# Wait order ahead of an instruction: the operand's wait before the buffer's, and the second score buffer awaited at its first matmul

### Which function is being tuned?

```python
def heads(q, k, v, gamma):                    # 8 heads of 8 rows, scores 256 x 256 for each
    s = einsum('bhdq,bhdl->bhql', q, k) / sqrt(8)
    return gamma * einsum('bhql,bhdl->bhdq', softmax(s), v)

x = x + heads(layernorm(x), ctx, ctx, gamma)
x = x + top4_of_16_experts(layernorm(x)) + shared_expert(layernorm(x))   # SwiGLU, 256 -> 128 -> 256
x = x + Wo @ (z - mha(Wq @ z, Wk @ ctx, Wv @ ctx))                        # z = layernorm(x), 8 heads of 32 columns
x = x + bitlinear_swiglu(layernorm(x))        # ternary weights, 8-bit activations, 256 -> 704 -> 256
```

### Which lines change?

No instruction that computes is added, removed or moved. Only semaphore waits change their order. Where a step waits for its operand and for its PSUM buffer, the operand's wait now comes first and the buffer's second (stages O, K, M, G, R, C and D on TensorE, and like pairs on VectorE and ScalarE). In the H and X steps the two buffer waits no longer stand together ahead of the eight matmuls: the first buffer's wait stands ahead of the first matmul, the second's ahead of the third, the first that writes that buffer. In C 7 the second half of the operand is awaited at the third group of matmuls, and in the last unit's D 24 and D 25 the first half's wait comes ahead of the buffer's. 

```diff
--- before.py
+++ after.py
@@ -590,8 +590,8 @@
         def _(act):
             def operand_rows(_, k):
                 if k == 0:
+                    act.wait_ge(rows_ready[1].sem, 1)
                     act.wait_ge(move_ready.sem, 1)
-                    act.wait_ge(rows_ready[1].sem, 1)
                     act.activation(kaug[0].rearrange("p (v s) l -> p v s l", v=2),
                                    score_buffer(0, "O", k)[:, :, :].rearrange("p v (s l) -> p v s l", s=2),
                                    ACT.Identity, bias=max_ones[:, 0:1]).then_inc(moved[1].sem, 1)
@@ -608,15 +608,17 @@
                 if k not in (2, 3):
                     return
                 side = 3 - k
+                if side == 1:
+                    act.wait_ge(c_in[u].sem, 16)
+                else:
+                    act.wait_ge(xn_ready.sem, xn_ready.at(u))
                 if u == 1:
                     act.wait_ge(rows_ready[side].sem, 1)
                 if u > 1:
                     act.wait_ge(rows_out[side].sem, rows_out[side].at(u - 2, 1))
                 if side == 1:
-                    act.wait_ge(c_in[u].sem, 16)
                     act.copy(xs[:, 1, 0, :], cx[u][:, :]).then_inc(ch_ready.sem, 1)
                 else:
-                    act.wait_ge(xn_ready.sem, xn_ready.at(u))
                     act.copy(xs[:, 0, 0, :], xn[:, :]).then_inc(xh_ready.sem, 1)
 
             def early_rows(u, k):
@@ -855,9 +857,9 @@
 
             def head_slot(u, k):
                 s, g0 = k // 2, 2 * (k % 2)
+                dve.wait_ge(s1_ready.sem, s1_ready.at(u, k))
                 if k == 0 and u > 0:
                     dve.wait_ge(mhl_ready.sem, mhl_ready.at(u - 1))
-                dve.wait_ge(s1_ready.sem, s1_ready.at(u, k))
                 dst = mneg[:, :, :].rearrange("p c (g s) -> p g c s", g=4)[:, g0:g0 + 2, :, s]
                 dve.tensor_reduce(dst, score_buffer(u, "H", k)[:, :, :].rearrange("p v (c l) -> p v c l", c=2),
                                   AX.X, ALU.max, negate=True).then_inc(s1_read.sem, 1)
@@ -1092,8 +1094,8 @@
                     out_scaled[u] = chain.mark(dve.tensor_scalar(column(1, u, 6), column(1, u, 4), ROOT / 127.0,
                                                                  wmean[:, 2:3], ALU.mult, ALU.mult))
                 if k == 25:
+                    dve.wait_ge(dn_ready.sem, dn_ready.at(u))
                     dve.wait_ge(chain.sem, out_scaled[u])
-                    dve.wait_ge(dn_ready.sem, dn_ready.at(u))
                     dve.scalar_tensor_tensor(xr[u][:, :], score_buffer(u, "D", 25)[:, 0, 0:L], column(1, u, 6),
                                              xr[u][:, :], ALU.mult, ALU.add).then_inc(xo_ready.sem, 1)
 
@@ -1150,9 +1152,9 @@
 
             def operand_rows(_, k):
                 side = 1 - k
+                pe.wait_ge(low_ready[side].sem, low_ready[side].at(0))
                 dst = score_turn(0, "O", k)
                 pe.wait_ge(move_ready.sem, 1)
-                pe.wait_ge(low_ready[side].sem, low_ready[side].at(0))
                 for s in range(4):
                     for j in range(2):
                         ins = pe.matmul(dst[:, s // 2, s % 2 * L:(s % 2 + 1) * L], move[:, side, j, s, :],
@@ -1160,25 +1162,27 @@
                 ins.then_inc(rows_ready[side].sem, 1)
 
             def values_in(u, k):
+                pe.wait_ge(c_in[u].sem, 16)
                 dst = score_turn(u, "K", k)[:, 0, :]
                 if u == 0:
                     pe.wait_ge(pool_constants.sem, IDENT_READY)
-                pe.wait_ge(c_in[u].sem, 16)
                 for c in range(2):
                     ins = pe.transpose(dst[:, c * P:(c + 1) * P], cx[u][:, c * P:(c + 1) * P], ident[:, :])
                 ins.then_inc(vt_ready.sem, 1)
 
             def head_scores(u, k):
                 s = k // 2
-                dst = [score_turn(u, "H", k + i) for i in range(2)]
                 if k == 0:
                     if u == 0:
                         for side in range(2):
                             pe.wait_ge(moved[side].sem, 1)
                     else:
                         pe.wait_ge(aug_in[u % 2].sem, aug_in[u % 2].at((u - 1) // 2, 3))
+                dst = [None, None]
                 for c in range(2):
                     for i in range(2):
+                        if c == 0:
+                            dst[i] = score_turn(u, "H", k + i)
                         for v in range(2):
                             r = slice(64 * i + 32 * v, 64 * i + 32 * v + 24)
                             ins = pe.matmul(dst[i][:, v, c * L:(c + 1) * L], qaug[u % 2][r, s, c * P:(c + 1) * P],
@@ -1187,8 +1191,8 @@
                             ins.then_inc(s1_ready.sem, 1)
 
             def maxima(u, k):
+                pe.wait_ge(mhl_ready.sem, mhl_ready.at(u))
                 dst = score_turn(u, "M", k)
-                pe.wait_ge(mhl_ready.sem, mhl_ready.at(u))
                 for c in range(2):
                     if u == 0:
                         ins = pe.transpose(dst[:, 0, c * P:(c + 1) * P],
@@ -1200,14 +1204,16 @@
 
             def transposed_scores(u, k):
                 s = k // 2
-                dst = [score_turn(u, "X", k + i) for i in range(2)]
                 if k == 0 and u == 0:
                     pe.wait_ge(mt_copied.sem, mt_copied.at(0))
                     pe.wait_ge(pick_ready.sem, 1)
                 if k == 0 and u > 0:
                     pe.wait_ge(max_in.sem, max_in.at(u - 1, 1))
+                dst = [None, None]
                 for c in range(2):
                     for i in range(2):
+                        if c == 0:
+                            dst[i] = score_turn(u, "X", k + i)
                         for v in range(2):
                             at = 64 * i + 32 * v
                             r = slice(at, at + (24 if u == 0 else 26))
@@ -1241,10 +1247,10 @@
                 ins.then_inc(pv_done.sem, 1)
 
             def quotient_rows(u, k):
+                pe.wait_ge(od_copied.sem, od_copied.at(u))
                 dst = score_turn(u, "G", k)[:, 0, :]
                 if u == 0:
                     pe.wait_ge(dve_constants.sem, TAKE_READY)
-                pe.wait_ge(od_copied.sem, od_copied.at(u))
                 for kind in range(2):
                     for half in range(2):
                         ins = pe.matmul(dst[:, kind * L:(kind + 1) * L],
@@ -1254,31 +1260,31 @@
 
             def router(u, k):
                 if k == 1:
+                    pe.wait_ge(y_ready.sem, y_ready.at(u))
                     dst = score_turn(u, "R", k)
-                    pe.wait_ge(y_ready.sem, y_ready.at(u))
                     for c in range(2):
                         ins = pe.transpose(dst[:, 0, c * P:(c + 1) * P], y[:, c * P:(c + 1) * P], ident[:, :])
                     ins.then_inc(yt_ready.sem, 1)
                 if k == 3:
+                    pe.wait_ge(yt_copied.sem, yt_copied.at(u))
                     dst = score_turn(u, "R", k)
                     if u == 0:
                         pe.wait_ge(const_in.sem, const_in.at(0, 2))
-                    pe.wait_ge(yt_copied.sem, yt_copied.at(u))
                     for c in range(2):
                         ins = pe.matmul(dst[:, 0, 0:NE], yT[:, c, :], gw[:, c, :], start=(c == 0), stop=(c == 1))
                     ins.then_inc(logits_ready.sem, 1)
 
             def expert(u, n):
                 m = u * NG + n
+                if n == 0:
+                    pe.wait_ge(ytl_ready.sem, ytl_ready.at(u))
+                if m >= 2:
+                    pe.wait_ge(ht_copied.sem, ht_copied.at(0, m - 2))
                 if u == 0:
                     pe.wait_ge(split_l.sem, n + 1)
                 if RING and m in (0, 1) and last_in_score[2] is not None:
                     for sem, value in score_read(*last_in_score[2]):
                         pe.wait_ge(sem, value)
-                if m >= 2:
-                    pe.wait_ge(ht_copied.sem, ht_copied.at(0, m - 2))
-                if n == 0:
-                    pe.wait_ge(ytl_ready.sem, ytl_ready.at(u))
                 width = (group_at[n + 1] - group_at[n]) // 2
                 parts = [(c, a, b) for c in range(2)
                          for a, b in ((wgu_h, yT_h[u % 2]), (wgu_l, yT_h[u % 2]), (wgu_h, yT_l[u % 2]))]
@@ -1322,16 +1328,16 @@
                                         proj[:, 1, :], start=True, stop=True)
                     ins.then_inc(kv_ready.sem, 1)
                 if k == 3:
+                    pe.wait_ge(z_ready.sem, z_ready.at(u))
                     dst = score_turn(u, "C", 3)
-                    pe.wait_ge(z_ready.sem, z_ready.at(u))
                     for c in range(2):
                         ins = pe.matmul(dst[:, 0, c * P:(c + 1) * P], z[p][:, c * P:(c + 1) * P], proj[:, 0, :],
                                         start=True, stop=True)
                     ins.then_inc(q_ready.sem, 1)
                 if k == 4:
```

(36 more changed lines are left out.)

### Where does the old version spend its time?

The page is one execution under the profiler, slowest core; times in us unless marked ns, Lnnn a source line. Parts: engine busy times, 40 slices in busy tenths (PEclk is TensorE's granted clock), DMA queues, the critical chain, the costliest instruction groups (busy, mean ns, idle before and its releaser), DMA issues.

```text
span 222.6 us, 3967 instructions; the slowest of 8 cores (219.6 to 222.6 us)
## 1 busy us (share of the span) xinstructions
PE 193.4 (87%) x1384; PEld 138.6 (62%) x1384; DVE 164.4 (74%) x450; ACT 111.4 (50%) x232; POOL 38.4 (17%) x43
## 2 busy tenths in 40 slices
PE   1768699966899999979989999999999999977784
PEld 0645574454657765646767777666867777854562
DVE  4896940299884996487899996624788779999873
ACT  3556458731778138666652345845542433533341
POOL 7428744580000000020000100000000010110100
PEclk9965555699679999999999999999999999999999
DMA  6999999568500002250100000001000000000001
GB/s 116 253 286 324 271 245 201 162 141 264 178 27 0 0 0 82 58 133 8 42 0 1 0 9 0 1 3 30 18 3 0 1 0 4 0 0 24 0 27 47
DMA packets 10139, 16.46 MB, mean 74 GB/s; under 512 B 2024, under 2 KB 7560, under 8 KB 9864
## 3 DMA queue, kind: packets, MB, share of 16 engines
q1 hardware_dynamic: 8856, 14.64, 23.8%
q10 hardware_dynamic: 1264, 1.57, 3.1%
HBM read 12.44 MB, written 2.88 MB: 69 GB/s over the span
## 4 chain that ended last, share of the span: by engine, by line
PE 50%; DVE 27%; issue 5%; DMA 5%; SPq 5%; ACT 5%; POOL 1%; ACTq 0%; DVEq 0%
PE GU L1287 15%; DVE mneg L862 9%; PE Y L1307 8%; PE OD L1238 6%; SPq L524 4%; DVE taken L894 3%; PE S L1214 3%; PE GU L1295 2%; DMA proj<-in_w_proj 2%; PE GU L1319 2%; DVE work L955 2%; DMA taken<-od_sb 2%; PE OD L1136 2%; PE S L1391 2%; ACT kmask L725 1%
## 5 line engine op out<-in xcount | busy, mean ns | idle before, releaser
L1287 PE MATMUL GU<-wgu_h,yT_split 128*128 128x512 f32 (+1 forms) x144 | 53.2, 418 | 0.3
L1307 PE MATMUL Y<-wd,work 128*128 128x256 f32 x136 | 35.1, 385 | 0.1
L862 DVE TENSOR_REDUCE mneg<-S 128x4 f32<-128x1024 f32 x27 | 32.1, 1219 | 2.4 <-PE S L1184 2.3
L1287 PEld LDWEIGHTS GU<-wgu_h,yT_split 128*128 128x128 f32 x144 | 27.6, 196 | 9.7 <-issue 2.4
L645 ACT ACTIVATE E<-S 128x1024 f32<-128x1024 f32 x30 | 29.7, 1026 | 7.5 <-PE S L1214 5.3
L1287 PE MATMUL GU<-wgu_l,yT_split 128*128 128x512 f32 (+1 forms) x72 | 28.3, 393 | 0.0
L1307 PEld LDWEIGHTS Y<-wd,work 128*128 128x128 f32 x136 | 23.9, 191 | 4.1 <-issue 0.8
L682 ACT ACTIVATE work<-GU 128x256 f32<-128x256 f32 (+1 forms) x36 | 13.4, 373 | 24.2 <-PE GU L1287 24.2
L939 DVE SCALAR_TENSOR_TENSOR work<-work,GU 128x256 f32<-128x256 f32 (+1 forms) x36 | 14.5, 402 | 12.6 <-ACT work L682 12.5
L691 ACT COPY work<-GU 128x256 f32<-128x256 f32 (+1 forms) x36 | 12.9, 362 | 21.1 <-PE GU L1295 20.7
L569 POOL TENSOR_TENSOR wgu_l<-late,wgu_h 128x1024 fp32r<-128x1024 f32 (+1 forms) x9 | 19.9, 2238 | 10.4 <-ACT wgu_h L605 10.4
(11 more groups left out here) (206 smaller groups left out, 327.3 us busy)
## 6 DMA issues: line engine op xcount, KB each, us to landing
late<-in_w_gu SPq DMA_DIRECT2D x8, 512.0 KB, 7.1
wd<-in_w_d SPq DMA_DIRECT2D x1, 2176.0 KB, 12.6
aug<-rows SPq DMA_DIRECT2D x8, 192.0 KB
late<-in_w SPq DMA_DIRECT2D x1, 1408.0 KB, 7.9
rows<-xs SPq DMA_DIRECT2D x4, 256.0 KB, 5.2
aug<-rows ACTq DMA_DIRECT2D x4, 192.0 KB
taken<-od_sb SPq DMA_DIRECT2D x24, 32.0 KB, 1.9
late<-in_w SPq DMA_DIRECT2D x1, 640.0 KB, 7.5
```

Source lines behind the costliest of these rows:

```text
L862: dve.tensor_reduce(dst, score_buffer(u, "H", k)[:, :, :].rearrange("p v (c l) -> p v c l", c=2), AX.X, ALU.max, negate=True).then_inc(s1_ ...
L1287: ins = pe.matmul(GU[m % 2][:, 0:width], b[:, c, :], a[:, at:at + width], start=(i == 0), stop=(i == len(parts) - 1))
L1307: ins = pe.matmul(Y[:, 0:L], hT[m % 3][:, i * P:(i + 1) * P], wd[:, e, :], start=(e == 0), stop=(e == NX - 1))
```

### What were the times without the change?

| | before |
|---|---|
| time, median of 3 runs | 225.93 us (224.16 to 226.59) |
| span of the profiled execution, slowest core | 222.6 us |
| spans of all cores in it | 219.6 to 222.6 us |
| granted TensorE clock, die 0 / die 1 | 0.934 / 0.945 |
| TensorE busy | 193.4 us (87%) |
| VectorE busy | 164.4 us (74%) |
| ScalarE busy | 111.4 us (50%) |
| chain that ended last | PE 50%, DVE 27%, issue 5%, DMA 5%, SP's queue 5%, ACT 5% |

### What was predicted before the run?

The prediction took TensorE to bound the middle of the kernel, with half of the chain its own work and 27% VectorE's. It summed 225.93 - 0.9 (score steps) + 0.3 (operand-bound steps) = 225.3 us, range 222.8 to 227.6.

### What happened to the run time?

Change in run time: -0.41%.

| | before | after |
|---|---|---|
| time, median of 19 runs each | 225.99 us | 224.96 us |
| ratio of the times | | 0.9959 (95%: 0.9942 to 0.9976) |
| span of the profiled execution, slowest core | 222.6 us | 223.0 us |
| instructions in the trace | 3,967 | 3,939 |
| TensorE busy | 193.4 us | 196.8 us |

The account below looks back on a forecast made before the run.

Parts of the forecast that it names:

- 0.9 us won in the score steps: H and X steps: 0.09 us for the second wait, about 19 steps on the chain, 1.7 us at most, half counted.
- 0.3 us lost in the operand-bound steps: R, C, M, D: buffer's wait still to pass after the operand's, up to 0.09 us in about a dozen chain steps.
- the wait written last rides on the matmul: R, C, M, D: queue blocked at the operand's wait still has the buffer's to pass, up to 0.09 us more latency.
- 0.33 us ahead of a score step against 0.24 us ahead of a transpose: After the last expert matmul: two waits before an X step, one before a transpose; about 0.09 us for the second.
- Starting early can't give much: H steps: all of TensorE's wait for VectorE is 2.2 us in three places, so starting early can't give much.
- The feared loss from splitting four matmuls that ran side by side: Score steps lose overlap; with about 25 operand-bound steps paying 0.09 us, some 3 us, 229 us; slower by over 1%: 0.15.

### Why the forecast of the time was right and its sum wrong

The forecast was 225.3 us, a gain of 0.6 us, the sum of 0.9 us won in the score steps and 0.3 us lost in the operand-bound steps. The time came to 224.96 us, a gain of 1.03 us. Both terms of the sum were wrong, the second in its sign. That they met near the right total is luck.

**The main cause.** It is the place of the wait that ends last. In the built program the wait written first stands on the instruction and the others in a separate wait ahead of it. Before, that put the buffer's wait, long met, on the matmul and the operand's wait in the separate instruction. A matmul behind a separate wait that ends last starts 146 ns after its operand is done; one whose own wait ends last starts after 55 ns. The change moves the operand's wait onto the matmul, so each exposed step (a step ahead of which TensorE stands idle until its last wait is met) whose operand comes last gains 0.09 us. With this part alone, the score steps left as before, the kernel took 225.11 us against 226.02 us before (ratio 0.9955, 0.9937 to 0.9972): the whole gain within its interval. In the traces, as the median of eight cores, the stretch from one and the same matmul, at 76 to 81 us, to VectorE's last instruction takes 140.50 us in the changed kernel and 140.53 us with this part alone, against 141.10 us before: 0.6 of the 1.03 us, net of the few steps whose buffer comes last and which went from some 55 to 146 ns. With the waits of the last two layers' steps alone put back to the old order, the kernel took 225.53 us, 0.57 us more than the changed one, and that stretch 141.03 us.

**Where the 91 ns go.** The traces also hold a record of every separate wait. Where one with a single semaphore ends last, its record starts 37 to 41 ns after the operand's end and is 51 ns long, and the matmul of an exposed step starts 55 to 58 ns after the record's end: 144 to 148 ns in all. A matmul with its own wait starts 52 to 58 ns after the operand's end. So 51 of the 91 ns are the separate wait's own record, and the other 40 lie around it. Where the separate wait holds two semaphores and the second comes last, its record is already open; it ends 43 to 47 ns after the producer, and the matmul starts after 100 to 103 ns. Such a wait in the wrong place costs 0.05 us and not 0.09 us.

**The step that failed.** The forecast took it that the wait written last rides on the matmul. From that it followed that the operand's wait, moved to the front, would leave one more wait to pass after it: +0.3 us. It is the reverse. The size of 0.09 us for a wait in the wrong place was right by coincidence: it was read from rows that don't show it, as the next paragraph says.

**The score steps.** The forecast read 0.33 us ahead of a score step against 0.24 us ahead of a transpose, and laid the 0.09 us between them to a second wait: 0.9 us to be won in some 19 steps. That step failed as well. The same two gaps are 0.33 and 0.23 us in the changed kernel, where the score step has no separate wait left. They belong to the change from one kind of matmul to the other, or to something else that stayed; the runs don't say to what. With the score steps split alone, and 26 instructions fewer, the dense stretch of experts and scores took 28.77 us against 28.81 us before. Waits that are met cost a busy TensorE next to nothing: when 21 separate waits, all met long before, were added to the changed kernel, it took 225.19 us and its last layers not 0.01 us more. In the time alone the score steps' part is less sharp: with their split alone the kernel took 225.61 us, 0.41 us less than before, and the interval of the ratio (0.9958 to 0.9993) reaches from 0.2 to 0.95 us. It is the traces that place no more than 0.3 us of it, and in the separate waits of the dense stretch no more than 0.04 us.

**Starting early can't give much.** This was about right. In the first unit's second H step, where TensorE and VectorE take turns over the ring, the pause between two maxima instructions fell from 0.99 to 0.69 us with the split, and up to the first X step 0.1 to 0.3 us came of it. In the dense stretches nothing did. The feared loss from splitting four matmuls that ran side by side, part of the way to 229 us, didn't come: the eight matmuls of a score step take 0.51 us before and after.

**What stays open.** 0.6 us are placed behind the landmark at 76 to 81 us and 0.1 to 0.3 us ahead of the first X step at 29 us. The rest falls between, where the traces can't be set side by side. The granted clock is 0.50 of full speed (1.2 GHz) from 27 to 32 us on every core, and the cores come back to 2.4 GHz at different times. The kernel before from 42 to 48 us, on core 0 and on core 1, and the changed kernel on core 0 (columns: stretch, its length, busy time of each engine, granted clock, DMA share, GB/s):

```profile
42.00:48.00 6.00, 5.54 (x52) 3.84 (x48) 5.03 (x5) 3.38 (x6) 6.00 (x3) 0.91 0.45 110
```

```profile
42.00:48.00 6.00, 4.20 (x37) 3.34 (x34) 5.59 (x7) 2.28 (x5) 5.72 (x4) 1.00 0.58 130
```

```profile
42.00:48.00 6.00, 6.00 (x40) 3.83 (x41) 4.72 (x4) 3.01 (x5) 5.91 (x3) 0.50 0.54 134
```

The stretch from the first X step to the transposes of the third unit's context takes, as the median of eight cores, 16.3 us in the profiled execution before and 18.6 us in the changed kernel's, yet the changed kernel's runs are the shorter ones. In the one profiled execution of each other kernel it takes 16.7 us with the operand's order alone, 18.6 us with the split alone and 18.3 and 18.0 us in the other two kernels with the split. This hints that the split delays the clock's return, but doesn't settle it.

The gain isn't one of the clock over the whole run: the mean granted clock of all cores is 0.933 over 28 runs of the kernel before and 0.934 over 17 runs of the changed kernel. The same records give the mean span of the eight cores, which isn't ruled by the slowest core alone: 221.93 us before, 220.69 us in the changed kernel, 220.81 us with the operand's order alone (9 runs) and 221.71 us with the split alone (11 runs), with standard errors of 0.11 to 0.15 us. By these the operand's order gives 1.12 us, the split 0.22 us, and both together 1.24 us, so the two parts nearly add up. The times of the slowest core (0.91 and 0.41 us against 1.03 us) say the same within their intervals. One reserve: with the operand's order alone the mean clock was 0.936, so a part of its 1.12 us may be the clock's.

The traces put a separate wait's record and then the matmul behind the operand (146 ns), where the matmul's own wait needs 55 ns. The Trainium skill, Perfetto Trace Analysis, "Identifying Dependency Chains", says that an instruction with waits on several engines may get EventSemaphore instructions put ahead of it; the built programs here have them. The same page, "Tensor Engine Instruction (MATMUL, LD_WEIGHTS)", draws a matmul as decoded and pushed into a wait queue before its semaphore wait begins, and "Sequencer-only Instruction (DRAIN, etc)" lets the sequencer take up the next instruction only when such a one is through. By this, a matmul behind a blocked separate wait has its decoding and its push still to come. The trace agrees with that order: the matmul starts 55 to 58 ns after the separate wait's record ends. That decoding and push lie in these is argued from the page; no run here takes them apart.

### What carries over to other kernels?

Before pricing an order of waits, look in the built program which wait stands on the instruction and which in a separate one ahead; here the first written was the one on it. Put there the wait that ends last, which needs a look at the profile for every step: it is mostly the operand's, but in a ring of few buffers at times the buffer's. If a separate wait of two semaphores can't be avoided, the last to come did better here as its second. The right place pays 0.09 us for each exposed step on the chain, in tails and hand-overs between engines; waits that are met may stay, and taking them out of a dense stretch of 28.8 us gave 0.04 us.

### What was not expected of the hardware?

- From the end of an operand to the start of the matmul that waits for it: 52 to 58 ns when the wait is the matmul's own, 144 to 148 ns when it is in a separate wait ahead; the same two values on eight cores, for operands from VectorE and from ScalarE.
- Between them, 100 to 103 ns when the separate wait holds two semaphores and the second comes last: so for the quantised rows' transposes of the first unit before the change, and for its router's logits after it.
- A separate wait that is met cost nothing that can be seen: with 21 of them more, the last unit's C 3 to the end stayed at 21.84 us.
- VectorE has it too: 0.40 us from the start of TensorE's last matmul to VectorE's last instruction with the matmul's wait in the separate place, 0.32 us with it on the instruction.
